# Pair scatter in rounds of 64 slots, with only the upper triangle of a round compared with itself

### What does this kernel compute?

```python
def _L1_gnn_ref(x, edge_index, W1, b1, W2, b2, W3, b3):
    ...
    deg = jax.ops.segment_sum(jnp.ones(src.shape[0], x.dtype), dst, num_segments=n)
    ...
def _L2_gnn_ref(x, edge_index, edge_attrs):
    def _segment_softmax(vals, idx, num_segments):
        seg_max = jax.ops.segment_max(vals, idx, num_segments=num_segments)
        e = jnp.exp(vals - seg_max[idx])
        seg_sum = jax.ops.segment_sum(e, idx, num_segments=num_segments)
        return e / seg_sum[idx]
    from_, to_ = (edge_index[0], edge_index[1])
    incoming_norm = _segment_softmax(edge_attrs, to_, n)
    outgoing_norm = _segment_softmax(edge_attrs, from_, n)
    norm = jnp.sqrt(incoming_norm * outgoing_norm)
    messages = norm[:, None] * x[from_]
    return jax.ops.segment_sum(messages, to_, num_segments=n)
def reference(...):
    edge_index = jnp.stack([src, dst])
    ...
    x = x + _L0_gnn_ref(h, edge_index, ...)
    x = x + _L1_gnn_ref(h, edge_index, ...)
    x = x + _L2_gnn_ref(h, edge_index, edge_weight)
    x = x + _L3_gnn_ref(h, edge_index, edge_attr_64, ...)
```

### What does the change do?

S becomes 64, so that each tile has one round and one comparison of a round with itself. The comparison of a round with itself covers 32 x 64 and then 32 x 32 slots instead of 64 x 64 (the quarter of later rows against earlier slots is left out). The entry of a pair is its first edge instead of its last. On VectorE, ScalarE and TensorE the body of a comparison lies in branches on q > r, r > q and q = r. The lane keys are made from the gathers that fill the slots, and the separate gather goes.

```diff
--- before.py
+++ after.py
@@ -31,7 +31,8 @@
 EP = EC * P
 ER = EP + P
 NO_NODE = 4095
-S = 32
+S = 64
+SH = S // 2
 B = 8
 SB = S // B
 GB = B + 1
@@ -47,7 +48,7 @@
 HG = 13
 KEY_DEG = 4000
 LS = N // P
-LW = 2 * S
+LW = S
 LB = 24
 LH = 4
 assert LS % 8 == 0 and LB % LH == 0 and LB <= S
@@ -148,7 +149,7 @@
     g["deg"] = s.sb("deg", [P, T])
     g["ni"] = s.sb("ni", [P, T, 4])
     g["nid_i"] = s.sb("nid_i", [P, T + 2], I32)
-    g["info"] = s.sb("info", [1, 9, T], I32)
+    g["info"] = s.sb("info", [1, 8, T], I32)
 
 
     g["PAIR"] = s.dram("PAIR", [NP * NP, 2])
@@ -378,12 +379,6 @@
                                        ALU.logical_shift_right))
             st.after(dve.tensor_reduce(krow[:, 0:1], row_f[:, 1, :], AX.X, ALU.max))
             st.after(dve.memset(g["info"][:, 4, :], 0))
-            st.after(dve.tensor_scalar(row_f[:, 0, :], row_f[:, 1, :], 1.5, None, ALU.is_gt))
-            st.after(dve.tensor_scalar(row_f[:, 2, :], g["iota_f"][0:1, 0:T], float(U - 1), None, ALU.add))
-            st.after(dve.tensor_tensor(row_f[:, 3, :], row_f[:, 3, :], row_f[:, 2, :], ALU.subtract))
-            st.after(dve.tensor_tensor(row_f[:, 3, :], row_f[:, 3, :], row_f[:, 0, :], ALU.mult))
-            st.after(dve.tensor_tensor(row_f[:, 3, :], row_f[:, 3, :], row_f[:, 2, :], ALU.add))
-            st.after(dve.tensor_scalar(g["info"][:, 8, :], row_f[:, 3, :], 1.0, None, ALU.add))
             st.after(dve.tensor_copy(g["info"][:, 4, 0:1], krow[:, 0:1]))
 
 
@@ -413,11 +408,10 @@
         v_steps = s.sem("v2_steps")
         exp_in, exp_out = s.sem("exp_in"), s.sem("exp_out")
         ms_ready, ms_out = s.sem("ms_ready"), s.sem("ms_out")
-        run64 = s.sb("run64", [P, T, LW], I32)
         high_i = s.sb("high_i", [P, T, LW], I32)
         place64 = s.sb("place64", [P, LW])
         deg_of = s.sb("deg_of", [P, T])
-        starts_ready, runs_in, long_in = s.sem("starts_ready"), s.sem("runs_in"), s.sem("long_in")
+        starts_ready, runs_in = s.sem("starts_ready"), s.sem("runs_in")
         slots_ready, slots_out = s.sem("slots_ready"), s.sem("slots_out")
         block = ctx.enter_context(nc.Block())
         NSTEP = 29
@@ -425,10 +419,6 @@
         @block.gpsimd
         def _(pool):
             rounds = pool.value_load(g["info"][0:1, 4, 0:1], min_val=1, max_val=U)
-            pool.wait_ge(starts_ready, 1)
-            for t in range(T):
-                at = bass.IndirectOffsetOnAxis(ap=start_i[:, t:t + 1], axis=0)
-                pool.indirect_dma_start(run64[:, t, :], None, g["src"].unsqueeze(1), at).then_inc(long_in, 16)
             with pool.Fori(0, rounds) as r:
                 wait_count(pool, starts_ready, r + 1, g["pool_turns"])
                 for t in range(T):
@@ -465,16 +455,15 @@
             dve.sem_inc(starts_ready, 1)
             st.mark(dve.tensor_scalar(place64[:, :], g["iota_f"][:, 0:LW], 1.0, None, ALU.add))
             st.mark(dve.tensor_copy(deg_of[:, :], g["ni"][:, :, 2]))
-            dve.wait_ge(long_in, 16 * T)
-            st.mark(dve.tensor_scalar(high_i[:, :, :], run64[:, :, :], int(math.log2(P)), None, ALU.logical_shift_right))
-            st.after(dve.tensor_copy(key[:, :, :], run64[:, :, :]))
+            dve.wait_ge(runs_in, 2 * T * 16)
+            st.mark(dve.tensor_scalar(high_i[:, :, :], srun[:, :, :], int(math.log2(P)), None, ALU.logical_shift_right))
+            st.after(dve.tensor_copy(key[:, :, :], srun[:, :, :]))
             st.mark(dve.tensor_copy(high[:, :, :], high_i[:, :, :]))
             st.after(dve.scalar_tensor_tensor(out=key[:, :, :], in0=key[:, :, :], scalar=float(LW),
                                               in1=free_bcast(place64[:, :], T, 0), op0=ALU.mult, op1=ALU.add))
-            valid64 = run64[:, :, :].rearrange("p t k -> p (t k)").bitcast(F32).rearrange("p (t k) -> p t k", k=LW)
-            st.after(dve.tensor_tensor(valid64, free_bcast(place64[:, :], T, 0), free_bcast(deg_of[:, :], 0, LW),
+            st.after(dve.tensor_tensor(tmp[:, :, :], free_bcast(place64[:, :], T, 0), free_bcast(deg_of[:, :], 0, LW),
                                        ALU.is_le))
-            st.after(dve.tensor_tensor(key[:, :, :], key[:, :, :], valid64, ALU.mult))
+            st.after(dve.tensor_tensor(key[:, :, :], key[:, :, :], tmp[:, :, :], ALU.mult))
             first = st.n
             dve.sem_inc(slots_out, 1)
             with dve.Fori(0, rounds) as r:
@@ -559,7 +548,8 @@
         zero_b = s.sb("sz", [P, P], BF16)
         places = s.sb("places", [P, 1])
 
-        counted, counted_later = bank(g, 0)[:, 0:S], bank(g, 1)[:, 0:S]
+        counted, counted_earlier = bank(g, 0)[:, 0:S], bank(g, 1)[:, 0:S]
+        skipped = s.sb("skipped", [P, SH], BF16)
         ex = s.sb("ex", [P, S * S + S])
         acc = s.sb("acc", [P, 2, S])
         beside = bank(g, 7)
@@ -603,7 +593,7 @@
         codes_turned, codes_copied, codes_out = s.sem("codes_turned"), s.sem("codes_copied"), s.sem("codes_out")
         left_ready, left_turned = s.sem("left_ready"), s.sem("left_turned")
         block = ctx.enter_context(nc.Block())
-        T_STEPS, U_STEPS, Q_STEPS = 1, 14, 12
+        T_STEPS, U_STEPS, Q_STEPS = 1, 14, 17
         LANE_STEPS = 9 + 2 * (LW // 8)
         code_groups = -(-T // 4)
 
@@ -635,12 +625,10 @@
             sp.dma_start(g["LACKS"], lacks[:, :, :].rearrange("p t s -> p (t s)")).then_inc(lists_out, 16)
             for t in range(T):
                 base = sp.value_load(g["info"][0:1, 3, t:t + 1], min_val=0, max_val=U)
-                second = sp.value_load(g["info"][0:1, 8, t:t + 1], min_val=1, max_val=U + T - 1)
-                sp.dma_start(g["AIDX"][:, bass.ds(base * S, S)], lists_i[:, t, 0:S]).then_inc(lists_out, 16)
-                sp.dma_start(g["AIDX"][:, bass.ds(second * S, S)], lists_i[:, t, S:LW]).then_inc(lists_out, 16)
+                sp.dma_start(g["AIDX"][:, bass.ds(base * S, S)], lists_i[:, t, :]).then_inc(lists_out, 16)
             sp.wait_ge(codes_copied, code_groups)
             sp.dma_start(g["CODES"].rearrange("t (s l) -> s t l", l=P), code_rows[:, :, :]).then_inc(codes_out, 16)
-            sp.wait_ge(lists_out, 16 * (2 * T + 1))
+            sp.wait_ge(lists_out, 16 * (T + 1))
             sp.wait_ge(codes_out, 16)
 
         @block.vector
@@ -671,6 +659,47 @@
                 ln.wait()
                 ln.after(dve.tensor_copy(lists[:, bass.ds(t, 1), :].squeeze(1), packed[:, :]))
                 assert ln.n == LANE_STEPS, ln.n
+
+            def weigh(n, same_round):
+
+                parts = [(0, SH, 0), (SH, S, SH)] if same_round else [(0, S, 0)]
+                sq = Steps(dve, pair_steps, n * Q_STEPS)
+
+                def each(op):
+                    at = S
+                    for lo, hi, k in parts:
+                        some = ex[:, at:at + (hi - lo) * (S - k)].rearrange("p (j k) -> p j k", k=S - k)
+                        sq.mark(op(some, lo, hi, k))
+                        at += (hi - lo) * (S - k)
+
+                sq.mark(dve.tensor_copy(weights_p, b[:, 1, :]))
+                dve.wait_ge(differs_free, n + 1)
+                each(lambda some, lo, hi, k: dve.tensor_tensor(
+                    differs[:, lo:hi, k:S], free_bcast(keys_p[:, lo:hi], 0, S - k), free_bcast(b[:, 0, k:S], hi - lo, 0),
+                    ALU.not_equal))
+                sq.wait()
+                dve.sem_inc(differs_ready, 1)
+                sq.mark(dve.tensor_copy(places[:, :], b[:, 2, S - 1:S]))
+                each(lambda some, lo, hi, k: dve.scalar_tensor_tensor(
+                    out=some, in0=differs[:, lo:hi, k:S], scalar=-BIG, in1=free_bcast(weights_p[:, k:S], hi - lo, 0),
+                    op0=ALU.mult, op1=ALU.add))
+                sq.wait()
+                dve.sem_inc(b_free, 1)
+                each(lambda some, lo, hi, k: dve.tensor_reduce(new[:, 0, lo:hi], some, AX.X, ALU.max))
+                sq.wait()
+                sq.after(dve.tensor_tensor(new[:, 0, :], acc[:, 0, :], new[:, 0, :], ALU.max))
+                each(lambda some, lo, hi, k: dve.tensor_tensor(some, some, free_bcast(new[:, 0, lo:hi], 0, S - k),
+                                                               ALU.subtract))
+                sq.after(dve.tensor_tensor(ex[:, 0:S], acc[:, 0, :], new[:, 0, :], ALU.subtract))
+                dve.sem_inc(ex_in, 1)
+                sq.mark(dve.tensor_copy(acc[:, 0, :], new[:, 0, :]))
+                dve.wait_ge(ex_out, n + 1)
+                each(lambda some, lo, hi, k: dve.tensor_reduce(new[:, 1, lo:hi], some, AX.X, ALU.add))
+                sq.after(dve.tensor_tensor(acc[:, 1, :], acc[:, 1, :], ex[:, 0:S], ALU.mult))
+                sq.after(dve.tensor_tensor(acc[:, 1, :], acc[:, 1, :], new[:, 1, :], ALU.add))
+                dve.sem_inc(g["v_turns"], 1)
+                if sq.n < Q_STEPS:
+                    dve.sem_inc(pair_steps, Q_STEPS - sq.n)
 
             def finish_lanes():
 
@@ -725,6 +754,7 @@
             dve.sem_inc(differs_free, 1)
```

(86 more changed lines are left out.)

### What did one profiled run look like?

The page is one execution under the profiler, slowest core; times in us unless marked ns, Lnnn a source line. Parts: engine busy times, 40 slices in busy tenths (PEclk is TensorE's granted clock), DMA queues, the critical chain, the costliest instruction groups (busy, mean ns, idle before and its releaser), DMA issues. The chain is left out here.

```text
span 6202.9 us, 78929 instructions
## 1 busy us (share of the span) xinstructions
PE 2063.9 (33%) x17719; PEld 1749.2 (28%) x17720; DVE 3131.3 (50%) x5322; ACT 818.4 (13%) x1147; POOL 3144.0 (51%) x3337
## 2 busy tenths in 40 slices
PE   2001122110000535666664366887577100000001
PEld 1001122110000425555553366777562000000000
DVE  9315777775534457888883344555444222222221
ACT  0201122211058101111110000000014000000000
POOL 0364765667730046555441665654100477777774
PEclk9999999999955667888885565666789555555555
DMA  9320000000059434333221232232229322222221
GB/s 411 131 28 14 6 6 5 5 5 3 3 196 325 171 75 69 74 70 68 60 50 28 48 46 43 50 48 56 115 101 398 63 47 56 55 54 48 52 48 36
DMA packets 360096, 490.94 MB, mean 79 GB/s; under 512 B 242335, under 2 KB 266144, under 8 KB 360016
## 3 DMA queue, kind: packets, MB, share of 16 engines
q0 software_dynamic: 118144, 135.58, 13.9%
q1 hardware_dynamic: 225072, 271.66, 13.0%
q10 hardware_dynamic: 16800, 82.74, 3.2%
HBM read 367.28 MB, written 122.44 MB: 79 GB/s over the span
## 5 line engine op out<-in xcount | busy, mean ns | idle before, releaser
L1724 POOL DMA_INDIRECT gathered<-TAB,gat_idx x1000 | 969.4, 969 | 317.5 <-issue 313.3
L880 POOL DMA_INDIRECT PAIR<-pair,pair_at x876 | 864.6, 987 | 395.8 <-issue 395.8
L2212 POOL DMA_INDIRECT e_rows<-FEATURES,e_idx x876 | 842.5, 962 | 275.8 <-issue 266.7
L1782 PE MATMUL banks<-at_z,ident 128*128 128x156 f32 (+1 forms) x4900 | 826.1, 348 | 246.5 <-DVEq L1918 246.5
L1782 PEld LDWEIGHTS banks<-at_z,ident 128*128 128x128 f32 x4900 | 817.1, 251 | 253.2 <-issue 253.2
L2320 DVE TENSOR_TENSOR e_z<-e_rows,e_attr 128x512 f32 x116 | 80.5, 694 | 927.3 <-DMA e_rows<-FEATURES,e_idx 859.3
L808 PE MATMUL banks<-differs,ident_b 128*128 128x32 bf16 (+6 forms) x3642 | 191.9, 221 | 805.4 <-DVEq L752 805.4
L2391 PE MATMUL banks<-ident,oxt 128*64 128x128 f32 x25 | 6.8, 417 | 1326.3 <-ACT oxt L2379 1326.3
L808 PEld LDWEIGHTS banks<-differs,ident_b 128*128 128x128 bf16 x3642 | 183.5, 119 | 811.0 <-issue 811.0
L1702 POOL DMA_INDIRECT own<-TAB,nidc x52 | 49.4, 951 | 659.8 <-DVEq L1903 400.1
L2391 PEld LDWEIGHTS banks<-ident,oxt 128*64 128x64 f32 x25 | 3.3, 157 | 1327.6 <-issue 1326.5
(11 more groups left out here) (412 smaller groups left out, 4388.1 us busy)
## 6 DMA issues: line engine op xcount, KB each, us to landing
PAIR<-fill ACTq DMA_DIRECT2D x25, 3200.0 KB, 34.7
rows<-PAIR SPq DMA_DIRECT2D x100, 800.0 KB
prow<-PAIR SPq DMA_DIRECT2D x25, 3200.0 KB
at_codes<-CODES SPq DMA_DIRECT2D x50, 768.0 KB
KEPT<-A SPq DMA_DIRECT2D x25, 800.0 KB, 14.6
A<-KEPT SPq DMA_DIRECT2D x25, 800.0 KB, 22.0
gathered<-TAB,gat_idx POOLq DMA_INDIRECT x1000
PAIR<-pair,pair_at POOLq DMA_INDIRECT x876, 2.1
```

The lines of the kernel that those rows point to most:

```text
L880: pool.indirect_dma_start(g["PAIR"], at, pair[:, k, c, :], None, bounds_check=OFF - 1, oob_is_err=False).then_inc(rest_out if j else first ...
L1724: pool.indirect_dma_start(G[:, b, c, :], None, left, at).then_inc(g_in[b], 16)
L1782: mm = pe.matmul(bank(g, 4)[:, 0:wd], g["ident"][:, :], z[:, b, k, :], start=(k == 0), stop=(k == NS - 1))
L2212: pool.indirect_dma_start(G[:, k, c, :], None, table, at).then_inc(g_in[q], 16)
```

### What were the times without the change?

| | |
|---|---|
| median of three executions | 6198.65 us (6197.7 to 6203.76) |
| the profiled execution: its time, its span | 6204.75 us, 6202.9 us |
| mean granted TensorE clock | 0.741 |
| GpSimd busy | 3144.0 us (51%) |
| VectorE busy | 3131.3 us (50%) |
| TensorE busy | 2063.9 us (33%) |
| ScalarE busy | 818.4 us (13%) |

### What was expected?

It took GpSimd's indirect DMAs, one every 1.29 us, and VectorE in the scatter's first half as the bounds; 86 us from the filling plus 42 us from the scatter made 128 us, so 6070 us, between 6035 and 6115.

### Faster or slower?

Change in run time: -2.4%.

| | before | after |
|---|---|---|
| median of four executions | 6201.2 us (6197.7 to 6209.45) | 6053.69 us (6051.21 to 6058.6) |
| ratio after / before | | 0.9764, 95% interval 0.9749 to 0.9779 |
| span of the profiled execution | 6202.9 us | 6056.8 us |
| VectorE starts the scatter / the next stage starts | 503.7 / 1772.9 us | 416.3 / 1624.7 us |

The kernel became 147.5 us faster.

The account below looks back on a forecast made before the run.

Parts of the forecast that it names:

- The filling: Filling the slots: 75 of 125 gathers and the second round go, scatter begins at about 418 us instead of 504, gain 86 us.
- The scatter: Scatter: light tiles lose about 40 us, heavy ones gain about 98, some lost at first tile and between; gain about 42 us.
- VectorE's tile: Scatter: a light tile costs VectorE about 45.5 us, under GpSimd's 46 us in heavy tiles, over its 41 to 31 in light ones.
- five wide operations: VectorE's tile in the scatter: operations of 1.23 us become about 3.5 us in each of five places, 11.5 us.
- the exponentials: VectorE's tile in the scatter: the exponentials add 2 us.
- small operations: VectorE's tile in the scatter: wider small operations add 0.7 us.
- the table load and branches: VectorE's tile in the scatter: a table load and branches between wait and exponential add some 3 us.
- the heavy tiles: Scatter, 13 tiles with two rounds before: 778 us for 533 slots becomes about 680 at GpSimd's pace, gain about 98 us.
- the light ones: Scatter, 12 tiles with one round before: self-comparison grows from 1024 to 3072 elements, so they lose about 40 us.
- 16 us lost at the first tile and in between: Scatter: the first tile comes 9 us later, and a few microseconds are lost between.
- a lead of some 36 us: Scatter's light tiles: VectorE's lead of some 36 us is used up before its slower tiles cost time.
- The other side: Scatter: branches and the 64-wide chain make a tile cost VectorE 54 us, outweighing the filling, 6236 us; slower given 0.02.

### Why was the prediction right, and where it was off?

**Direction and range held.** Forecast were 6070 us (6035 to 6115) and a gain of 128 us; measured were 6053.69 us and 147.5 us.

**The main cause.** The change has two gains, both by what GpSimd's queue of indirect DMAs has to do or to wait for. In the filling, 75 of 125 gathers and the whole second round went, and the scatter started 87.4 us earlier. In the scatter, which took 60.8 us less, GpSimd sends the same 876 DMAs, 1.29 us each, but it starves less: its gaps fell from 96 to 25 us. The gaps were VectorE's: a tile with two rounds (13 heavy ones of 25) cost it 59.5 us, for four comparisons and two round ends, against 46.4 us for the 36 slots that GpSimd sends for such a tile; now every tile costs it 44.1 us. That VectorE's time sets the gaps was shown in both directions: with the full 64 x 64 square compared (6 us more a tile) the gaps were 110 us and the kernel took 88 us more; with ScalarE's branches removed (1.7 us less a tile) they were 8 us and it took 17 us less; and in the kernel before, with maximum, exponentials and sum left out where a round meets a later one (1.8 us less in each heavy tile), they fell from 96 to 80 us and it took 20 us less. One wide round gains nothing in the scatter by itself: with the full square the scatter took 28 us more than before the change, and the corner left out turns this into a gain. Whether less work alone, in rounds of 32 slots, would have given all of it was not shown, and the second round of the filling was not put back by itself.

**The filling, forecast 86 us, measured 87.4.** The terms held within 2 us: gathers landed at 333.4 us (forecast 333), VectorE needed 25.3 us (27), the stores 55 us (55), and the scatter began at 416.3 us (418). With the separate key gather put back, the scatter started 23 us later and the kernel took 22 us more.

**The scatter, forecast 42 us, measured 60.8: the step that was mis-sized is VectorE's tile.** The prediction wrote 45.5 us; its terms, 28.5 for the light tile of before, 11.5 for five wide operations, 2 for the exponentials, 0.7 for small operations and 3 for the table load and branches, add up to 45.7. The trace shows 44.1. The part with the largest error is the table load and branches between VectorE's wait and the exponentials. The rows, before and then after:

```profile
1184.89 1.08 ACT L858 ACTIVATE ex<-ex 128x1056 f32<-128x1056 f32 x1 [22.44 <-DVEq L762]
1186.01 1.23 DVE L765 TENSOR_REDUCE banks<-ex 128x32 f32<-128x1024 f32 x1 [0.87 <-ACT ex L858]
```

```profile
1217.92 1.28 ACT L886 ACT_TABLE_LOAD   x1 [35.40 <-DVEq L694]
1219.22 2.82 ACT L886 ACTIVATE ex<-ex 128x3136 f32<-128x3136 f32 x1
1222.07 3.42 DVE L697 TENSOR_REDUCE banks<-ex 128x32 f32<-128x2048 f32 x2 [4.26 <-ACT ex L886]
```

VectorE waited 4.26 us for ScalarE instead of 0.87, which is 3.39 us more; 1.74 of them are the longer exponential (2.82 against 1.08 us), so load and branches cost 1.65 us and not 3. The five wide operations added 11.0 us (3.42 against 1.23 each), not 11.5, and 1.2 us are left for the small ones, not 0.7. In the last ten tiles VectorE no longer waits for GpSimd, so there its time counts in full: 1.5 us too much in each are about 15 us, and the gain was underrated by 19. ScalarE without its branches, 17 us faster, shows what such a step is worth.

**Errors that cancelled.** The prediction had the heavy tiles gain 98 us, the light ones lose 40, and 16 us lost at the first tile and in between. By the times of GpSimd's slots the heavy ones gained 91, the light ones lost 21, and 9 were lost at the two ends. So the light tiles alone were wrong by 19 us, and the other two errors, 7 us each, cancelled by luck. The 98 rest on a slip: 533 slots at the 1.29 us that the prediction itself names are 688 us and not 680, and the trace has 688. The count was off as well: the 525th slot, at 1310.57 us, is the first after VectorE wrote the first light tile's entries at 1308.69 us, so the heavy tiles have 524 slots and the light ones 352.

This case's kernel pays a table load for every exponential, and where it stands decides its price. Behind the branches it came after the wait for VectorE; with the wait directly ahead of the exponential it ran before it, at the same 1283 ns. The Trainium skill, "ScalarE: Activation LUTs", section "What ACT_TABLE_LOAD costs", states about 1283 ns for the load and a drain of about 1380 ns with it for every switch to a different set. On the load the trace agrees to the digit. The drain does not show in it: the exponential started 1.30 us after its load did (1217.92 and 1219.22 us), and the load for the logarithm behind it at 1222.05 us, 0.01 us after the exponential ended.

**Light tiles.** The prediction had these 12 tiles (degrees up to 32, 32 slots or fewer to send) lose 40 us, because VectorE now compares 3072 elements in each instead of 1024, after a lead of some 36 us over GpSimd was used up. VectorE's work on each rose from 28.5 to 44.1 us, 187 us over the 12, and GpSimd lost only 23 us in gaps, all in the last three tiles: the lead, and VectorE's own waiting in the light tiles before the change (83 us in eight of them), swallowed the rest. With the light tiles compared on 32 slots alone, over 100 us of VectorE work went and the kernel took 17 us less.

**What the prediction left out.** It let the stage end with the last slot. That held only because the lists of the tiles are now stored by 25 DMAs instead of 50: with 50 again, SyncE's chain behind VectorE's last tile ended at 1646 us, past GpSimd's last slot at 1616, and the kernel took 26 us more. So 25 of the scatter's 61 us could not have been had without the halved stores. Before the change the last slot ended at 1767.1 us, 1.1 us ahead of the last store's end, so this near tie was to be seen:

```profile
1767.71 0.43 SPq L642 DMA_DIRECT2D CODES<-code_rows  x1
```

**The other side.** The prediction's way to a slower kernel was a tile that costs VectorE 54 us; at 49 us it saw the scatter gain nothing. With the full square a tile cost about 50 us and the scatter alone took 1297 us, more than the 1269 us before the change; the filling still made the whole kernel 0.9906 of before. The mechanism was real; in the changed kernel, at 44.1 us, its condition was not met.

### What carries over to other kernels?

When one engine feeds a queue of another with two buffers between them, follow both through the items one by one, since a total of either tells nothing: what counts are the items in which the feeder takes longer, after its lead is used up. Look for a third chain that ends just before the second, here the stores behind the last tile; a faster main path uncovers it. Put the wait of an activation directly ahead of it: with the wait ahead of a branch, the table load came after the wait here, and load and branches together cost 17 us.

### What did the runs show of the hardware that was not expected?

Work left out of VectorE's chain is not won when another engine had been hidden behind it. In the kernel before, with maximum, exponentials and sum left out where a round meets a later one, 6.9 us of work went from each heavy tile; 2.7 us came back at once as a wait for TensorE's counts, and in all 1.8 us a tile were won.

The granted clock moved without moving the time. TensorE's granted clock in the scatter's window reads 0.98 before (its upper level, 2.4 GHz, nearly throughout) and 0.50 after (1.2 GHz). After, it reads 1.00 up to 182 us and 0.50 from 186 us on, behind the last of TensorE's transposes at 178.7 us; before, it stayed at 1.00 over the same pause. The changed kernel itself ran at a mean clock of 0.738 in one execution, 6051.21 us, and of about 0.62 in three, 6051.87 to 6058.6 us. With ScalarE's branches removed TensorE does the same work in the scatter at the other level (stretch, its length, TensorE busy and number of matmuls, clock, DMA share, GB/s), the changed kernel and then this one:

```profile
416.00:1625.00 1209.00, 208.66 (x3353) 0.50 0.04 7
```

```profile
416.00:1625.00 1209.00, 208.58 (x3353) 0.98 0.06 12
```

The 3353 matmuls took 208.7 and 208.6 us. Why the clock reads differently was not settled. VectorE waited for TensorE's counts neither before nor after the change, so nothing in the result hangs on it.
